# Transformer block, batch pipeline: the token transposes of the batch two ahead moved from step 3 to step 2

### Which function is being tuned?

```python
h = _adaln(x, t_vec, Wss1, bss1)            # (1 + s) * layernorm(x) + sh
qkv = _linear(h, Wqkv, bqkv).reshape(B, L, 3, nh, hd)
scores = einsum('bhqd,bhkd->bhqk', q, k) / sqrt(hd) + attn_mask + attn_bias
scores = where(key_padding_mask[:, None, None, :], big_neg, scores)
w = softmax(scores, axis=-1)
attn_out = einsum('bhqk,bhkd->bhqd', w, v)
x = x + _linear(attn_out, Wproj, bproj)
h2 = _adaln(x, t_vec, Wss2, bss2)
return x + _linear(gelu(_linear(h2, Wmlp1, bmlp1)), Wmlp2, bmlp2)
```

### What was edited?

On TensorE the four transposes of the normalized tokens of batch b+2 (into the PSUM bank `job_y`) stand at the end of step 2, behind the projection of batch b-2, and no longer at the end of step 3. ScalarE's rounding `scale_high(b + 2)` stands in step 3 ahead of that step's exp, not in step 4; VectorE's `split_scaled(b + 2)` stands at the end of step 3, not of step 4. It applies to the batches 0 to 13. No operation is added or removed, and the waits of each stay as they were.

```diff
# ScalarE, batch()
-                    if s == 4 and nxt2:
+                    if s == 3 and nxt2:
                         scale_high(b + 2)
...
# VectorE, batch()
-                    if s == 4 and nxt2:
+                    if s == 3 and nxt2:
                         split_scaled(b + 2)
...
# TensorE, batch()
-                    if s == 3 and nxt2:
+                    if s == 2 and nxt2:
                         pe.wait_ge(v_evacuated, b + 2)
                         transpose_x(b + 2)
```

### What does the profiler show before the change?

How to read it: one execution, slowest core, us unless ns; L and a number is a source line. 1 busy time by engine, 2 the same in 40 slices (tenths; PEclk the granted TensorE clock), 3 DMA queues, 4 the chain that set the end, 5 groups by cost and what they waited for, 6 DMA issues and landing times.

```text
span 569.2 us, 19499 instructions
## 1 busy us (share of the span) xinstructions
PE 534.3 (94%) x6408; PEld 471.2 (83%) x6408; DVE 426.0 (75%) x1638; ACT 310.4 (55%) x657; POOL 339.9 (60%) x347
## 2 busy tenths in 40 slices
PE   3689899999999999999999988899999999999998
PEld 3688778878787787887878767589999999999998
DVE  4546788998898989899899887547676567665763
ACT  4223686776777677777677775553224322343240
POOL 3617898898889889889889999722111211112100
PEclk9875999999999999999999998899999999999999
DMA  8494667776876876877687684000100001000001
GB/s 294 162 168 86 139 117 160 155 108 145 178 134 121 170 156 101 159 152 114 142 181 129 126 168 69 3 1 1 37 18 18 18 18 37 18 18 18 34 23 38
DMA packets 38891, 56.04 MB, mean 98 GB/s; under 512 B 4742, under 2 KB 31692, under 8 KB 38860
## 3 DMA queue, kind: packets, MB, share of 16 engines
q1 hardware_dynamic: 37904, 54.05, 46.0%
q10 hardware_dynamic: 956, 1.61, 1.3%
HBM read 34.63 MB, written 20.99 MB: 98 GB/s over the span
## 4 chain that ended last, share of the span: by engine, by line
PE 89%; DVE 5%; issue 3%; DMA 1%; ACT 0%; ACTq 0%; DVEq 0%; POOL 0%; POOLq 0%
PE trans_ps L1015 12%; PE attn_ps L1031 11%; PE scores_ps L999 11%; PE job_y L948 5%; PE attn_ps L948 5%; PE attn_ps L949 5%; PE attn_ps L950 5%; PE scores_ps L948 4%; PE scores_ps L950 4%; PE scores_ps L949 4%; PE job_y L949 4%; PE job_y L950 4%; PE job_y L957 3%; PE job_x L948 2%; PE job_x L950 2%
## 5 line engine op out<-in xcount | busy, mean ns | idle before, releaser
L345 POOL TENSOR_TENSOR shifted<-shifted,row_max 128x512 f32<-128x512 f32 x256 | 260.4, 1043 | 39.2 <-DVE row_max L769 39.1
L769 DVE CUSTOM_DVE_ANT_0 shifted<-scores_ps,bias 128x256 f32<-128x256 f32 x512 | 186.3, 420 | 42.7 <-PE scores_ps L999 39.0
L1015 PE MATMUL trans_ps<-ident,shifted 64*128 64x64 f32 x2048 | 89.3, 228 | 6.3 <-issue 4.8
L340 POOL TENSOR_TENSOR ln_rs<-ln_ve,minus_half 128x2 f32<-128x2 f32 x32 | 22.4, 701 | 118.7 <-DVE ln_ve L647 118.7
L1015 PEld LDWEIGHTS trans_ps<-ident,shifted 64*128 64x128 f32 x2048 | 80.9, 142 | 12.5 <-issue 12.2
L491 ACT ACTIVATE probs_t<-trans_ps 128x512 f32<-128x512 f32 x128 | 69.4, 597 | 33.8 <-PE trans_ps L1015 32.5
L491 ACT ACTIVATE more_probs<-trans_ps 128x512 f32<-128x512 f32 x128 | 69.6, 599 | 23.4 <-PE trans_ps L1015 23.3
L999 PE MATMUL scores_ps<-stack 49*128 49x256 f32 x512 | 66.3, 336 | 8.4 <-DVE row_max L769 7.1
L443 ACT ACTIVATE hT<-job_y,mod 128x256 f32<-128x256 f32 x32 | 16.3, 561 | 105.8 <-PE job_y L957 105.8
L948 PE MATMUL attn_ps<-w_hi,gelu_hi 128*128 128x256 f32 x240 | 68.3, 284 | 0.0
L949 PE MATMUL attn_ps<-w_lo,gelu_hi 128*128 128x256 f32 x240 | 67.0, 279 | 0.0
(11 more groups left out here) (170 smaller groups left out, 1260.7 us busy)
## 6 DMA issues: line engine op xcount, KB each, us to landing
stack<-qk_parts SPq DMA_DIRECT2D x186, 128.0 KB
qk_parts<-qk SPq DMA_DIRECT2D x30, 512.0 KB, 5.9
tokens<-in_x_dram SPq DMA_DIRECT2D x16, 256.0 KB, 5.0
out_dram<-result SPq DMA_DIRECT2D x15, 256.0 KB, 2.1
probs_t<-in_L_cond_Wmlp_dram SPq DMA_DIRECT2D x1, 1024.0 KB, 8.2
result<-in_L_cond_Wmlp_dram SPq DMA_DIRECT2D x4, 256.0 KB, 5.5
stack<-pad_scores SPq DMA_DIRECT2D x64, 4.0 KB
qk_parts<-qk SPq DMA_DIRECT2D x4, 256.0 KB, 2.6
```

The lines of the kernel that those rows point to most:

```text
L340: pool.tensor_tensor(ln_rs[:], ln_ve[:], minus_half[:], ALU.pow).then_inc(ln_rstd, 1)
L345: pool.tensor_tensor(s, s, row_max[:, u, :].unsqueeze(2).to_broadcast([P, 2, S]), ALU.subtract).then_inc(shift_done, 1)
L769: dve.tensor_tensor_reduce(out=shifted[:, u % 8, qt], in0=scores_ps[SCORE_BANKS[u]][:, qt], in1=bias[:, qt], scale=1.0, scalar=-FLT_MAX, o ...
L1015: last = pe.transpose(trans_ps[half][:, k, (2 * kt + qt) * 64:(2 * kt + qt + 1) * 64], shifted[rows, 2 * (p % 4) + k, qt, kt * P:(kt + 1) ...
```

### How fast was the old version?

| | |
|---|---|
| median of 3 runs | 568.73 us |
| the profiled execution | 571.02 us, span 569.2 us, granted TensorE clock 0.97 |
| TensorE busy | 534.3 us (94% of the span) |
| VectorE busy | 426.0 us (75%) |
| GpSimd busy | 339.9 us (60%) |
| ScalarE busy | 310.4 us (55%) |
| the chain that ended last | TensorE 89%, VectorE 5%, issue 3%, DMA 1% |

### Faster or slower?

The edit cost 0.58% of the run time.

The kernel with the change takes 574.21 us (median of 20 runs, 570.39 to 577.42). In the same comparison the kernel before takes 572.62 us (median of 20, 567.48 to 576.09), so the 568.73 us of its first three runs lay low in its spread. The comparison of these runs gives a ratio of 1.0058, 95% interval 1.0033 to 1.0083: some 3.3 us slower (0.0058 x 572.6; the medians alone differ by 1.6 us).

The account below looks back on a forecast made before the run. TensorE was taken to bound the attention part. 14 batches times 0.55 to 0.6 us gave 7.7 to 8.4 us, a little less for the first batches: 568.7 + 7.6 gives about 576.3 us, range 571.5 to 580.

Parts of the forecast that it names:

- Step 3 already stands at the length of the loop through VectorE: TensorE's step 3, 1.59 us, waits on VectorE reading a PSUM bank; removing about 0.6 us of token transposes leaves 1.6 us.
- The exp of step 3 moves with the scores, and the earlier rounding fits ahead of it: On ScalarE, the exp follows the scores; rounding fits in its 1.52 us wait, so nothing is gained elsewhere.
- Step 2 grows by 0.55 to 0.6 us: On TensorE, token transposes join a step full of projection matmuls; it grows by some 0.6 us, all on the path.
- 14 batches lose it; the first ones a little less: 14 batches times 0.55 to 0.6 us make 7.7 to 8.4 us; a little less, as first batches have other waits.

### Why the direction was right and the size too large

The change makes the kernel slower by a factor of 1.0058 (interval 1.0033 to 1.0083), some 3.3 us. The main cause: in the batches 2 to 13 the token transposes leave a step that is no shorter without them. From the scores of step 3 TensorE has to wait until VectorE has read the first unit before it may write the next scores into that PSUM bank, and this takes 1.60 us, whether TensorE works meanwhile or not. With the transposes in step 3 the step took 1.59 us without a listed wait; without them it took 1.60 us, 0.60 of it a wait for the row maximum; and with four transposes put back as a filler it was again 1.60 us. In all three the next scores started 0.23 us behind the start of VectorE's row maximum. Step 2, where the transposes went, has no such slack and grew from 2.53 to 2.97 us. So each batch went from 20.36 to 20.80 us, and 12 batches lose 5.3 us. With the move in the batches 2 to 13 alone the kernel took 1.0081 of its time before (1.0037 to 1.0126).

Against it stands a gain at the start. With the move in the batches 0 and 1 alone the kernel took 0.9952 of its time before (0.9918 to 0.9986), 2.7 us less. The two parts together, -0.48% and +0.81%, make +0.33%, which with their intervals agrees with the 0.58% of the whole change.

The steps of the prediction:

- *Step 3 already stands at the length of the loop through VectorE, so taking the transposes out of it saves nothing.* Right, to 0.01 us: 1.59 us before, 1.60 us after. That length could be estimated before the change from step 6, where TensorE already waited for VectorE and which took 1.66 us.
- *The exp of step 3 moves with the scores, and the earlier rounding fits ahead of it.* Right: rounding starts at 167.69, the exp at 168.55, and the transposes of step 4 come 2.32 us after the scores of step 3, where it was 2.31 before. With rounding and residual left in step 4 and only the transposes moved, the batch was as long, 20.79 to 20.82 us.
- *Step 2 grows by 0.55 to 0.6 us.* Too large: 0.44 us. The transposes' length was read in step 3, where 0.67 us pass from their start to the next scores; but there the loop sets when these scores start, so this is not the transposes' own price. Behind the projection they run 0.53 us from their start to the next scores (166.89 to 167.42), and the projection's last matmul is followed after 0.12 us (166.77 to 166.89) where it was 0.21 us to the scores before (191.28 to 191.49). So 0.53 - 0.09 = 0.44 us.
- *14 batches lose it; the first ones a little less.* This step failed: 12 lose it. Batches 0 and 1 have no projection in step 2, and there step 2 too stands at the length of a loop: TensorE waited for VectorE's row maximum, 1.07 us in batch 0 and 0.60 us in batch 1. So at the higher clock the transposes are free there in either step. In batch 0 step 2 took 1.86 us before and after, and both steps together took 3.55 us in the old order at the higher clock (with the batches 2 to 13 alone moved) and 3.63 us in the new one. Batch 1 took 19.03 us before and 19.05 us after. The trace before showed these waits; only a steady batch in the middle was read.
- The granted clock was not thought of at all. In the two profiles where batch 0 kept its old order, TensorE stayed at or fell back to 1.2 GHz and came back to 2.4 GHz only between 58 and 60 us; in all four with the new order it came to 2.4 GHz between 44 and 48 us and stayed there past 60 us. At the higher clock the two steps of batch 0 take 3.55 us in the old order too, so their drop from 4.48 to 3.63 us needs no filled wait; what the new order does at the lower clock no run shows. Over the runs the mean clock was 0.967 in the old order and 0.974 with the first two batches moved. Nearly all of the 2.7 us goes with the clock: among runs at a mean clock of 0.976 the kernel before took 569.2 and 568.8 us, and with the first two batches moved 568.4 to 569.0 us. An estimate from the 23 runs of the kernel before says the same: from a clock of 0.955 (576.81 us) to 0.979 (568.31 us) the time falls by 3.5 us for each 0.01, which makes 2.5 us for 0.007.

So moving the transposes of the first two batches brings the higher clock back sooner; why it does isn't shown. It isn't simply less idle time: with the first two batches alone moved, the wait of 1.07 us ahead of the scores of step 3 became two, of 0.32 us there and 0.77 us ahead of those of step 4. The Trainium skill, "TensorE: Matmul & The Clock Gate", section "A second HAM failure mode: psum-queue depth-cycling", says that frequent short idle times between groups of matmuls can make the clock swing between its two levels. The trace agrees in so far as the clock, with the batches 2 to 13 alone moved, fell from 1.00 (46 to 48 us) to 0.80 (48 to 50 us) and 0.50 (52 to 56 us), behind a wait for a PSUM bank of 1.07 us; but the low clock went on from 52 to 56 us, while TensorE was busy 4.00 of 4 us.

The predicted total (576.3 us, 1.3% slower) thus had the right sign and the right mechanism for the steady batches, and a loss of 7.6 us where about 3.3 us were measured: 5.3 us for the steady batches, less a gain of 2 to 3 us at the start. That its range, 571.5 to 580 us, held the 574.21 us was in part luck, as the base was low: the kernel before took 568.73 us in the first three runs and 572.62 us over 20. On that later base the same loss of 7.6 us would have given 580.2 us.

### What carries over to other kernels?

Before moving work from one step of an in-order engine to another, find for both steps the loop through the other engines that sets their least length. In this kernel work inside that length was free, and work in a step without such a wait cost 0.44 us for four transposes. Where a step stands at that length, the time from its last job to the next step is not the price of that job. Read the first and last iterations of a pipeline apart from the middle: where a job is missing, other steps have the hole. Here the move cost 5.3 us in the twelve batches with a projection and next to nothing in the two without one, where the kernel gained 2.7 us, nearly all of it by the clock. So one rule for all batches was the wrong choice. And compare times of one kernel at the same granted clock before a difference of a few us is read.

### What did the runs show of the hardware that was not expected?

- The time of one and the same kernel varied with TensorE's granted clock: 23 runs of the kernel before lay between 568.31 us (clock 0.979) and 576.81 us (0.955). That is more than the whole effect of the change, so a pair of single profiles (spans 569.2 and 568.6 us) showed the wrong sign. The Trainium skill, "TensorE: Matmul & The Clock Gate", section "What's actually happening", says that the number of matmuls at the low clock differs from run to run of a kernel. These runs fit that by their mean clocks; the matmuls were not counted.
- The order of four transposes in the first two of 16 batches changed the mean granted clock of the runs, from 0.967 (23 runs) to 0.974 (12 runs). TensorE's waits in steps 2 and 3 of batch 0 were 1.07 us before, and 0.32 and 0.77 us with those batches moved.
- From the start of VectorE's record of the row maximum to the next scores on TensorE, 0.23 us passed, in the kernel before, the changed one and the one with the filler alike.
